# A 64-step DLRM kernel on one core: its 54-step loop written out as straight code on every engine

## The edit

The helper `steps` calls all 64 steps with constants (`j` is None), so that no engine has a loop: the waits, the addresses and the slices that were worked out from `j` become constants, and every engine's program holds the 64 steps one behind the other. Order, tiles, buffers and operations stay as they were.

```diff
-BODY = 6
-HEAD_STEPS = 4
-TAIL_STEPS = 6
...
 def at(c, j):
 
-    return c if j is None else j * BODY + c
+    return c
...
 def nth_of(c, j, ring):
 
-    return c // ring + 1 if j is None else j * (BODY // ring) + (c // ring + 1)
+    return c // ring + 1
...
         def steps(eng, step):
 
-            for c in range(HEAD_STEPS):
-                step(c, None)
-            with eng.Fori(0, (NB - HEAD_STEPS - TAIL_STEPS) // BODY) as j:
-                for c in range(HEAD_STEPS, HEAD_STEPS + BODY):
-                    step(c, j)
-            for c in range(NB - TAIL_STEPS, NB):
+            for c in range(NB):
                 step(c, None)
```

## The computation

```python
def _cin_layer(h, x0, W, b):
    z = jnp.einsum('bhd,bmd->bhmd', h, x0).reshape(bsz, H * M, d)
    out = jnp.einsum('bcd,oc->bod', z, W) + b[None, :, None]
    return jax.nn.relu(out)

e = jnp.stack([tbl_0[ids[:, 0]], ..., tbl_31[ids[:, 31]]], axis=1)   # 1024 x 32 x 64
out0 = _cin_layer(e, e, W0, b0)                                      # 1024 x 128 x 64
direct1 = _cin_layer(out0[:, :64, :], e, W1, b1)
z = jnp.sum(jnp.concatenate([out0[:, 64:, :], direct1], axis=1), axis=-1)
h = jnp.maximum(jnp.concatenate([z, dense_ctx], axis=1) @ W_top1 + b_top1, 0.0)
h = jnp.maximum(h @ W_top2 + b_top2, 0.0)
y = h @ W_top3
```

## The kernel as it stood

| what | value |
|---|---|
| median of 3 runs | 2124.02 us (2118.13 to 2124.91) |
| profiled execution: its own time | 2131.92 us |
| profiled execution: its span | 2130.1 us |
| PE busy | 2082.3 us, 98% |
| DVE busy | 2034.8 us, 96% |
| ACT busy | 1437.4 us, 67% |
| POOL busy | 1076.8 us, 51% |
| share of the chain that ended last | PE 88%, DVE 3%, issue 3%, ACT 2% |

### Profiler output for the unedited kernel

One profiled execution on the slowest core, in us unless ns is written; L12 is line 12 of the kernel. 1 busy time (PEld: TensorE's weight loads), 2 busy tenths in 40 slices (PEclk: granted clock), 3 DMA queues, 4 the chain that ended last, 5 costly groups with the idle time before them and its releaser, 6 DMA issues.

```text
span 2130.1 us, 25168 instructions
## 1 busy us (share of the span) xinstructions
PE 2082.3 (98%) x6728; PEld 1256.3 (59%) x6728; DVE 2034.8 (96%) x720; ACT 1437.4 (67%) x4752; POOL 1076.8 (51%) x387
## 2 busy tenths in 40 slices
PE   3999999999999999999999999999999999999999
PEld 1566666666566655565665666566555656666664
DVE  3999999999999999999999999999999999999992
ACT  2567667767667667667677677677677667667664
POOL 4364564464464458953554554454585644654100
PEclk8999999999999999999999999999999999999999
DMA  6787777677677777676677677677676676687650
GB/s 196 185 198 161 167 186 165 162 185 163 166 183 163 166 181 153 167 185 146 174 190 149 172 190 149 171 191 148 171 185 148 177 180 152 177 182 156 166 95 0
DMA packets 165075, 351.80 MB, mean 165 GB/s; under 512 B 24737, under 2 KB 86433, under 8 KB 164866
## 3 DMA queue, kind: packets, MB, share of 16 engines
q1 hardware_dynamic: 156802, 342.61, 68.4%
q0 software_dynamic: 8192, 8.40, 1.5%
HBM read 187.34 MB, written 12.59 MB: 94 GB/s over the span
## 4 chain that ended last, share of the span: by engine, by line
PE 88%; DVE 3%; issue 3%; ACT 2%; DMA 1%; SPq 0%; POOL 0%; DVEq 0%; ACTq 0%
PE out L582 86%; DVE prods L482 3%; PE out L642 1%; ACT prod_hi L737 1%; DVE prod_lo L510 1%; ACT out L780 1%; PE out L689 1%; ACT out L767 1%; DMA hid<-act 0%; DMA gathered<-table,idx_now 0%; DMA xs<-gathered 0%; PE out L678 0%; PE out L692 0%; PE spare L678 0%; PE out L671 0%
## 5 line engine op out<-in xcount | busy, mean ns | idle before, releaser
L582 PE MATMUL out<-prods,w_sb 128*128 128x512 f32 (+1 forms) x2688 | 1188.8, 586 | 32.1 <-DVE prods L491 20.5
L482 DVE TENSOR_TENSOR prods<-rot,hid 128x4096 f32<-128x4096 f32 x256 | 1131.2, 4419 | 6.1 <-DMA hid<-act 6.1
L737 ACT CAST prod_hi<-prods 128x2048 fp32r<-128x2048 f32 (+1 forms) x320 | 594.2, 1857 | 612.7 <-PE out L582 530.5
L582 PEld LDWEIGHTS out<-prods,w_sb 128*128 128x128 f32 x2688 | 509.2, 191 | 567.9 <-issue 514.9
L416 POOL DMA_INDIRECT gathered<-table,idx_now x256 | 799.3, 3122 | 69.3 <-issue 68.1
L425 POOL TENSOR_TENSOR prod_lo<-prods,prod_hi 128x1792 fp32r<-128x1792 f32 x62 | 252.5, 4073 | 872.8 <-ACT prod_hi L737 872.7
L510 DVE TENSOR_TENSOR prod_lo<-prods,prod_hi 128x2048 fp32r<-128x2048 f32 x258 | 588.4, 2281 | 25.4 <-ACT prod_hi L737 25.4
L582 PE MATMUL out<-prod_hi,w_hi 128*128 128x512 f32 (+1 forms) x1280 | 510.0, 479 | 5.5 <-DVE prod_lo L510 5.5
L582 PE MATMUL out<-prod_lo,w_hi 128*128 128x512 f32 (+1 forms) x1280 | 396.1, 390 | 0.0
L582 PE MATMUL out<-prod_hi,w_lo 128*128 128x512 f32 (+1 forms) x1280 | 395.4, 390 | 0.0
L582 PEld LDWEIGHTS out<-prod_hi,w_hi 128*128 128x128 f32 x1280 | 237.5, 189 | 157.9 <-issue 120.2
(11 more groups left out here) (44 smaller groups left out, 183.3 us busy)
## 6 DMA issues: line engine op xcount, KB each, us to landing
rot<-xs SPq DMA_DIRECT2D x256, 512.0 KB, 6.4
hid<-act SPq DMA_DIRECT2D x128, 512.0 KB, 8.0
hid<-act SPq DMA_DIRECT2D x256, 256.0 KB, 7.7
base<-xs SPq DMA_DIRECT2D x64, 512.0 KB
xs<-gathered SPq DMA_DIRECT2D x64, 128.0 KB, 6.1
stack<-turn_hi SPq DMA_DIRECT2D x128, 64.0 KB, 2.5
stack<-turn_lo SPq DMA_DIRECT2D x128, 64.0 KB, 2.5
gathered<-table,idx_now POOLq DMA_INDIRECT x256, 5.8
```

What stands on the lines that cost most here:

```text
L482: nc.vector.tensor_tensor(out_ap, tiles[:, :, :].rearrange("p (a t) n -> p a t n", a=2), factor.to_broadcast([P, NT, N]).rearrange("p (a t ...
L582: return nc.tensor.matmul(acc[:, at_col:at_col + z.shape[-1]], w, z, start=start, stop=stop)
L737: nc.scalar.copy(prod_hi[slot][:, c], split_prod[sslot].rearrange("p t n -> p (t n)")[:, c]).then_inc(hi_ready, 1)
```

## Forecast, written ahead of the run

TensorE and VectorE were taken to bound the steps together. Removing the loop turns was put at 13 us, between 8.8 and 23.5 us: 2124 - 13 = 2111 us, range 2097 to 2128.

## Measured

About level: a run takes 0.49% less time than it did.

| kernel | median | runs | ratio to before |
|---|---|---|---|
| before | 2123.59 us | 2118.13 to 2124.91 | |
| written out | 2111.47 us | 2110.33 to 2117.02 | 0.9951 (95%: 0.9936 to 0.9966) |

The written-out kernel is faster by 12.1 us, 0.5%.

A forecast was written before the change was run, and what follows sets the result against it.

The forecast's parts named there:

- a saving of 13 us: At the loop turns: picked between 8.8 us (only TensorE's gaps close) and 23.5 us (VectorE's lost time also slows matmuls).
- the right place: At a loop turn the chain passes through ScalarE's loop line, then 5.47 us in which it issues nothing.
- TensorE's visible idle time of 8.8 us: Matmuls from 60 to 2118 us: 2058 - 2049.2 us idle, the saving if only TensorE's gaps close.
- VectorE's of 23.5 us: VectorE's 50.5 us idle less 26.9 us at the end; saved if its lost time also slows matmuls after turns.
- TensorE and VectorE bound the steps together: Steps: both engines busy for all of 33 us in straight steps; an unbroken step takes 31.73 us.
- nine turns on each engine: Step loops: the change removes nine turns per engine; a window with one shows VectorE idle 2.67 us, TensorE 0.74 us.
- The strongest way to the other side: Written-out steps: straight code stops for fetches at, say, 18 places, giving 2133 us; held unlikely, slower overall 0.12.
- The 0.55 MB: Instructions fetched before the change; the written-out program, about four times as long, might stop for its fetch.

## Review

### Why the prediction was right

**The main cause.** The time before was lost at the 8 jumps back of ScalarE's loop. At each one ScalarE issued nothing for 4.4 to 6.2 us, waiting for its own next instructions, while the other engines were back in 0.28 us at most. In the profiled execution these gaps made eight steps longer by 14.5 us together. With ScalarE alone written out the kernel took 2112.39 us, against 2111.47 us with all five engines written out and about 2123 us before; with the four others written out and ScalarE in its loop it took 2123.84 us. Nothing beyond the spread of the runs is left for the loops of the other four engines.

**The size.** The forecast was 2111 us, from a saving of 13 us; the saving was 12.1 us. The prediction had the right place (a turn, with the chain standing in ScalarE's loop line), but that 13 us came so near was in part luck, as it was picked between two bounds and not worked out. The bounds were TensorE's visible idle time of 8.8 us and VectorE's of 23.5 us. VectorE's does lie at the jumps, as eight pauses of 2.1 to 4.0 us, but neither is the price itself. TensorE's idle time is too small: in the window from 558 to 591 us it was 0.74 us, while the step there was longer by 33.27 - 31.73 = 1.54 us, because matmuls that come after a late product run less densely and still count as busy (20 of them took 6.51 us behind one, while in an unbroken step 20 take 31.27 x 20/102 = 6.13 us). VectorE's is too large, since it makes up part of what it lost. The exact account is step by step: a jump costs ScalarE's gap minus 3.37 us, the time by which ScalarE can be late before TensorE feels it. That gave 14.5 us in the profiled execution of before and 10.0 us in that of the kernel in which only ScalarE kept its loop; the timed 12.1 us lies between.

**What was wrong in it: "TensorE and VectorE bound the steps together".** The windows showed VectorE busy for 33 of 33 us, and that was taken for no slack. Two rows of VectorE's timeline, the same product of 128x128 elements, in the written-out kernel and then in the kernel with only ScalarE looped, the step after a jump:

```profile
745.43 1.11 DVE L447 TENSOR_TENSOR turn<-turn_a,turn_b 128x128 f32<-128x128 f32 x1
```

```profile
784.50 0.28 DVE L459 TENSOR_TENSOR turn<-turn_a,turn_b 128x128 f32<-128x128 f32 x1
```

The instruction takes 0.28 us when VectorE is late and shows 1.11 us in the steady state: 0.83 us of what counts as busy there is not needed (what it waits for in them, no view shows). A step that VectorE begins late takes it 30.88 us instead of 31.73 us. So TensorE alone sets the step, at 31.73 us, and VectorE has 0.85 us a step in hand. The same reading made the price of a long jump of VectorE too high: with 18 steps in its loop body each of two jumps was expected to cost some 4 us, and the kernel took 2122.71 us, as before. Work queued on VectorE hid all but 0.89 us of the gap, and its slack of one step covers about that: the 128x128 product behind the jump took 0.28 us there.

**What was wrong in it: nine turns on each engine.** Nine turns have eight jumps back, and only ScalarE's are dear. What sets them apart is the length of the way back. Counted in the trace over one turn, waits and register work included, ScalarE runs 565 instructions, VectorE 191, SyncE 252, GpSimd 65 and TensorE 1317. With a body three times as long VectorE ran 567 in a turn, and its gap rose from 0.24 to 5 us. TensorE, with the longest body, pays nothing, so one length for all engines does not explain it; from the runs alone only VectorE's and ScalarE's are comparable.

What ScalarE waits for can be dated. Queue 14, an instruction queue, in two windows of the trace of before, the third gap whole (751.7 to 758 us) and its end (756 to 758 us):

```profile
q14 instruction: 1, 0.01, 0.3%
```

```profile
q14 instruction: 1, 0.01, 1.0%
```

One packet of 8 KB, and it comes late in the gap. By the start times of the packets it is so in all five traces that have a loop: each of the 28 long gaps (26 of ScalarE, 2 of VectorE) holds a packet of queue 14 that starts 1.9 to 4.8 us after the branch, and the new turn begins 1.5 to 2.0 us after that start; none of the 120 short gaps holds a packet of an instruction queue. So the long gap is a wait for an instruction fetch, and its length varies with when the packet starts; what delays the packet stays open.

The Trainium skill, "Runtime: NRT & Kernel Launch", section "Instruction fetch mechanics", says that most engines hold 512 instructions and TensorE 2048, and that a taken branch to a target outside what is held has to wait for a fetch. The counts above agree with it: 565 and 567 are over 512, 252 is under it, and 1317 is under 2048. These runs show only that the limit of VectorE and ScalarE lies between 191 and 565 if it is the same for both; where it lies was not tried.

**The strongest way to the other side did not happen.** It was that straight code, four times as long, stops for its own fetching. With the loops gone one instruction queue moved 0.87 MB instead of 0.23 MB, and no step after the opening is over 31.73 us. The 0.55 MB on which the prediction put this danger were the other queue's alone, and there straight code fetched no more: 67 packets before, 68 after. With ScalarE alone written out, the gain was the same, and that queue moved 50 packets (0.41 MB): ScalarE's straight code took fewer packets than its loop, whose long body is fetched again (6 packets in the turn from 752 to 943.5 us).

**The loss depends on when an engine jumps.** ScalarE came to its branch with nothing left to execute: before the third jump its branch ran at 751.7 us, and its last copy ended at 751.8 us. VectorE came to its own jump with 4.8 us of work still to do (739.3 to 744.07 us), and of a gap of 5.10 us only 0.89 us showed as idle time.

### What to carry to other kernels

A loop's price is read at its jump, engine by engine: from the branch to the first instruction of the next turn, and then from one step of the bounding engine to the next; the idle shares of the engines gave 8.8 and 23.5 us for what was about 12. Here one engine of five paid it, so writing out that engine alone, or giving it a body three times as long (2113.78 us), brought nearly all of the gain and left the other programs short. An engine that shows 100% busy may still have slack: compare the same instruction in a step that comes late, here 0.28 us against 1.11 us.

### What the runs showed of the hardware

The gap at a long jump is a wait for instructions and is not fixed: 3.49 to 6.22 us over the 26 jumps of ScalarE and the 2 long ones of VectorE in these traces, 4.38 to 6.22 us for the same loop in one execution, where the short ones of the other bodies took 0.28 us at most. Each long gap ended 1.5 to 2.0 us after the start of an 8 KB packet on an instruction queue. And an engine's branch can run well ahead of its arithmetic, so that nearly all of a 5 us gap is hidden where work is queued, and none of it where the engine has just caught up.
